# Window attention stack: loop turns of two tiles, feed-forward groups of 256 tokens, and the key projection in two halves

## The chip, the cores and the metric

The kernel runs on one core of one Trainium2 chip. The metric is the device time of one execution in microseconds; the time of a kernel is the median of several runs. The traces come from one profiled execution, and times in them count from its first instruction.

## The reference

A sequence of 2048 tokens of 128 channels passes through four blocks: a gated recurrent block, a stack of window attention and feed-forward (six layers), one full attention of 16 heads, and the same stack a second time. Only the two stacks are touched. The kernel takes them without batches, as one sequence. One layer computes, with weights of its own:

```python
# attention over windows of 32 tokens, each sees itself and the one before
h = shift_tokens(x)                      # half of the channels come from the token before
q, k, v = split(h @ Wqkv)                # 16 heads of 64
q, k = l2norm(q) * qs, l2norm(k) * ksc
q = q*cos*scale + rotate_half(q)*sin*scale
k = k*cos/scale + rotate_half(k)*sin/scale
x = x + local_attention(q, k, v) @ Wo    # sim*8, mask, softmax, times values
# feed-forward
h = shift_tokens(x)
xn = layernorm(h) * g + b
a, gate = split(xn @ W1 + b1)            # 341 each
x = x + (a * gelu(gate)) @ W2 + b2
```

## The kernel before

The stack keeps the residual as `hT`, channels on partitions and 2048 tokens along. Tokens are cut into tiles of 128, and tiles into groups of `GT` = 4, that is 512 tokens (`GW`). There are `NG` = 4 groups to a layer, and one turn of the innermost loop is one group. Each engine runs its own program, a loop over six layers and in it a loop over four turns (`tensor_turn`, `scalar_turn`, `vector_turn`, `gpsimd_turn`, `sync_turn`); inside a turn the tiles are written out one after another. The order of the work on each engine is that of the code. Engines meet at semaphores. `Signal` counts how often an event has happened since the start, and a wait for an event of a turn computes its count from the turn's number in registers; `settle` is a semaphore increment after some such waits.

The work of one tile is spread over several tiles' slots. In the slot of tile j TensorE transposes the probabilities of j (L814), transposes queries and keys of j+1 (L779), multiplies the probabilities of j with the values (`attend`, L829, 64x64 matmuls), transposes the context of j (L842), adds the mask (L793) and computes the scores of j+1 (L800), projects the context out (L850), and projects v, q and k of j+3 (L767). ScalarE computes the exponentials of j (L1033), squares q and k of j+2 (L1001), and copies what TensorE transposed out of PSUM (L1039 probabilities, L1025 queries, L1027 and L1028 keys, L1046 context) and the values of j+3 (L1014). VectorE multiplies q and k of j+2 with the rotary tables (L1169), sums their squares (L1175), divides the context (L1198), and shifts the scores by their maximum (L1180, L1183). GpSimd rotates and normalises (L1320, L1351). SyncE issues ten DMAs a tile that lay the values out for the 64x64 matmuls (`copy_values`, L715 to L718), and the loads of the next layer's weights at fixed places between them.

The feed-forward of a group follows in the next turns: the shifted residual is transposed twice (L858, for the statistics in slot 0 and for the normalisation in slot 1), the normalised tokens are transposed back in slot 2 (L864), the grow matmuls (L870, L871) and gelu and gate come in slot 3, and the shrink (L877) and the addition to the residual (L1246) in slot 0 of the turn after.

PSUM has three wide slots of two banks and two narrow banks. `psum_orders` lists their uses in the order of the program; each use takes the next slot in rotation, and `wait_room` makes TensorE wait until the use three places before (two for the narrow banks) has been read. The `preload_act_table_set` after the gelus and the first gelu each load ScalarE's function table anew, once in a turn.

## Time and profile before

| | |
|---|---|
| median of 3 runs | 6125.32 us |
| lowest, highest | 6122.82, 6141.59 us |
| the profiled execution's own time | 6130.4 us |
| its span, first to last instruction | 6128.6 us |
| TensorE busy | 5282.7 us (86%) |
| VectorE, ScalarE, GpSimd busy | 4332.3, 3710.0, 2448.9 us |
| mean granted TensorE clock | 0.965 of full speed |

The first stack lies at about 200 to 2130 us, the second at about 4150 to 6120 us. "Idle before" an instruction is the time its engine stood still in front of it, and the name behind the arrow is what ended that wait; "issue" means that the profile shows nothing that was waited for. Matmuls overlap, so the distance between two starts says more than one duration. PEld are TensorE's weight loads, PEldq the instructions that its sequencer handles alone.

### The profile page before, as it was taken

How to read it: one execution, taken by the hardware profiler on the slowest of the kernel's cores; microseconds unless marked ns; L12 is line 12 of the kernel's file. 1: busy time of each engine (PE TensorE's matmuls, PEld its weight loads, DVE VectorE, ACT ScalarE, POOL GpSimd, SP SyncE). 2: the span in 40 equal slices, each digit the busy share in tenths (PEclk: the TensorE clock that was granted, in tenths of full speed). 3: DMA queues.
4: the chain of work that ended last, by engine and by line, in shares of the span. 5: the costliest groups of instructions: out<-in, count | busy, mean ns of one | idle time of the engine just before them, and what ended most of it. 6: DMA issues, size and time to landing. Idle time of an engine off the chain costs nothing. (4 is left out here: it accounts for less than half of the span.)

```text
span 6128.6 us, 193615 instructions
## 1 busy us (share of the span) xinstructions
PE 5282.7 (86%) x74708; PEld 3783.6 (62%) x74756; DVE 4332.3 (71%) x5879; ACT 3710.0 (61%) x7309; POOL 2448.9 (40%) x2162
## 2 busy tenths in 40 slices
PE   3788888888888769999999999977888888888888
PEld 1455665656565457777777777765656555555555
DVE  4666766767676668888888888875666666666665
ACT  2455555555555457777777777764555555555554
POOL 0455555555555421021021021115555555555554
PEclk8899999999999989999999999988999999999999
DMA  0222222222222200000000000012222222222222
GB/s 27 64 58 73 58 68 57 71 61 71 59 71 55 66 3 3 1 3 3 1 3 3 1 3 1 1 39 53 67 60 57 66 58 70 55 70 58 68 59 64
DMA packets 192627, 265.59 MB, mean 43 GB/s; under 512 B 55586, under 2 KB 83400, under 8 KB 191560
## 3 DMA queue, kind: packets, MB, share of 16 engines
q1 hardware_dynamic: 191816, 253.30, 16.2%
q8 instruction: 689, 11.29, 0.8%
q14 instruction: 122, 1.00, 0.1%
HBM read 46.60 MB, written 1.05 MB: 8 GB/s over the span
## 5 line engine op out<-in xcount | busy, mean ns | idle before, releaser
L1320 POOL TENSOR_TENSOR f_qk<-f_prod 128x1024 f32<-128x1024 f32 x392 | 927.4, 2366 | 1096.6 <-DVE f_prod L1169 928.8
L767 PE MATMUL ps<-f_wqkv,f_xs 128*128 128x512 f32 x2376 | 1074.0, 598 | 29.3 <-ACT f_xs L984 18.6
L1169 DVE TENSOR_TENSOR f_prod<-ps,f_tab 128x2048 f32<-128x2048 f32 x392 | 888.1, 2286 | 55.5 <-ACT f_sq L1001 33.2
L1824 DVE TENSOR_REDUCE b_mx<-ps 128x1 f32<-128x512 f32 x1028 | 685.4, 688 | 191.1 <-PE ps L1553 185.0
L1700 ACT ACTIVATE b_p_hi<-ps 128x512 fp32r<-128x512 f32 x1024 | 614.4, 601 | 282.5 <-PE ps L1561 270.4
L1351 POOL TENSOR_TENSOR f_qk<-f_qk,f_stat 128x1024 f32<-128x1024 f32 x392 | 737.2, 1902 | 32.8 <-POOL f_stat L1344 32.8
L767 PEld LDWEIGHTS ps<-f_wqkv,f_xs 128*128 128x128 f32 x2376 | 437.5, 193 | 490.6 <-issue 478.5
L1819 DVE TENSOR_TENSOR b_p_lo<-ps,b_p_hi 128x512 fp32r<-128x512 f32 x1024 | 684.1, 683 | 53.8 <-ACT b_p_hi L1700 50.5
L1561 PE MATMUL ps<-ident,b_pr 128*128 128x128 f32 x4096 | 637.1, 278 | 87.2 <-DVE b_p_lo L1819 65.0
L1717 ACT ACTIVATE b_pr<-ps,b_nm 128x512 f32<-128x512 f32 x1024 | 699.6, 689 | 0.0
L1014 ACT ACTIVATE f_vtok<-ps 128x1024 f32<-128x1024 f32 x198 | 202.8, 1024 | 810.2 <-PE ps L767 507.1
L1190 DVE TENSOR_REDUCE f_rs<-f_pr 128x16 f32<-128x1024 f32 x192 | 234.2, 1220 | 639.7 <-ACT f_pr L1033 639.7
L1561 PEld LDWEIGHTS ps<-ident,b_pr 128*128 128x128 f32 x4096 | 471.9, 141 | 304.3 <-DVE b_p_lo L1819 256.6
L1573 PE MATMUL ps<-b_p_hi,b_v 128*128 128x256 f32 x2048 | 568.2, 309 | 1.4
L779 PE MATMUL ps<-ident,f_qk 128*128 128x128 f32 x3104 | 457.8, 295 | 126.5 <-ACT f_pT L1039 111.3
L1903 POOL TENSOR_TENSOR b_both<-b_qkv 128x1024 f32<-128x1024 f32 x36 | 68.2, 1895 | 1241.4 <-ACT b_qkv L1685 1241.4
L1573 PE MATMUL ps<-b_p_lo,b_v 128*128 128x256 f32 x2048 | 511.6, 282 | 0.0
L1552 PE MATMUL ps<-b_k_hi,b_q 128*128 128x512 f32 x1028 | 475.1, 462 | 21.8 <-ACT b_pr L1717 20.8
L779 PEld LDWEIGHTS ps<-ident,f_qk 128*128 128x128 f32 x3104 | 361.1, 150 | 194.1 <-issue 111.0
L1027 ACT ACTIVATE f_kT<-ps 128x512 f32<-128x512 f32 x388 | 232.1, 598 | 392.5 <-PE ps L779 392.5
L1175 DVE TENSOR_REDUCE f_stat<-f_sq 128x16 f32<-128x1024 f32 x392 | 465.9, 1209 | 0.0
L829 PE MATMUL ps<-f_vbd,f_pT 64*32 64x64 f32 x24576 | 317.0, 232 | 130.3 <-issue 130.3
(200 smaller groups left out, 10125.7 us busy)
## 6 DMA issues: line engine op xcount, KB each, us to landing
f_vbd<-f_vtok SPq DMA_DIRECT2D x1176, 128.0 KB
f_vbd<-f_vtok SPq DMA_DIRECT2D x784, 64.0 KB
f_wqkv<-in_Wqkv SPq DMA_DIRECT2D x42, 512.0 KB, 4.5
f_wo<-in_Wo SPq DMA_DIRECT2D x14, 512.0 KB, 5.2
f_w<-in_W SPq DMA_DIRECT2D x14, 341.0 KB
f_tabs<-in_tabs SPq DMA_DIRECT2D x2, 2048.0 KB
f_w<-in_W SPq DMA_DIRECT2D x28, 64.0 KB
b_w<-in_b_Wkv SPq DMA_DIRECT2D x18, 64.0 KB, 2.1
```

The source lines that it names most:

```text
L767: last = pe.matmul(dst[:, 512 * half:512 * half + 512], xs[:, j * P:(j + 1) * P], w, start=True, stop=True)
L779: last = pe.transpose(narrow_bank(use)[:, c * P:(c + 1) * P], src, ident[:])
L1169: v.tensor_tensor(prod[u][:], src.unsqueeze(2).broadcast_to([P, H, 2, DH]), tab[j % 2][:, u].unsqueeze(1).broadcast_to([P, H, 2, DH]), ALU ...
L1320: pool.tensor_tensor(qk[j % 2][u][:].rearrange("p h (s c) -> p h s c", s=2), plain, swapped, ALU.add) \
L1351: pool.tensor_tensor(dst[:], dst[:], st.unsqueeze(2).broadcast_to([P, H, DH]), ALU.mult) \
L1552: pe.matmul(ps[:, b, :], q2[:, i * P:(i + 1) * P], k_hi[:, 512 * b:512 * b + 512], start=True, stop=False)
L1561: last = pe.transpose(ps[:, PT_BANK + b % 2, k * P:(k + 1) * P], pr[i % 2][:, (KB * b + k) * P:(KB * b + k + 1) * P], ident[:])
L1573: last = pe.matmul(ps[:, C_BANK, 0:QG * P], v2[:, t, h2].rearrange("p r c -> p (r c)"), part[:, t].rearrange("p a b -> p (a b)"), start=(t ...
L1700: act.activation(p_hi[g % 2][:, KB * b:KB * b + KB, i % QG, :], ps[:, PT_BANK + b % 2, :].rearrange("p (a c) -> p a c", c=P), ACT.Copy) \
L1717: act.activation(pr[i % 2][:, 512 * b:512 * b + 512], ps[:, b, :], ACT.Exp, bias=nm[:, i % 2:i % 2 + 1], accum_out=rs[:, i // QG % 4, i % ...
L1819: v.tensor_tensor(p_lo[g % 2][where], ps[:, PT_BANK + b % 2, :].rearrange("p (a c) -> p a c", c=P), p_hi[g % 2][where].bitcast(F32), ALU.s ...
L1824: v.tensor_reduce(mx[:, i % 2, b:b + 1], ps[:, b, :], axis=AX.X, op=ALU.max).then_inc(bank_max.sem, 1)
```

## The change

A turn has two tiles (`GT` = 2), a group 256 tokens, and a layer eight turns; a tile's loop body is written out twice instead of four times. The steps on a tile stay the same, and q, k and v are still projected three tiles ahead.

- The feed-forward of a group now takes three turns instead of two (`LEAD` = 3). In each turn slot 0 has the shrink and the statistics, slot 1 the grow and the normalisation, each over 256 columns. The normalised tokens that slot 0 transposes back are those of the turn before. The two smaller grow outputs share one wide PSUM slot (`ff_bank`), and the transposed residual moves from a narrow bank to a wide slot.
- The projection of k is split in two halves of 512 columns. The first comes where it was, at the end of the slot; the second comes in the next slot, between the transposes of the probabilities and those of the queries. ScalarE squares k in two halves, one before and one after its copies of the probabilities.
- ScalarE copies the values after the exponentials instead of before them; VectorE has one order of its steps in all tiles (both products, division, both sums).
- SyncE's weight loads stand at other places: grow after both copies of turn 1, shrink after the first copies of turn 2, the projections in turn 6, output in turn 7.
- The function table is loaded twice in each turn, so twice as often. The end of the stack has one more group to finish.

The diff, cut to its core:

```diff
-GT = 4
+GT = 2
...
-SPACING = TURNS + 2
+LEAD = 3
+SPACING = TURNS + LEAD
...
-        wide += [("ctx", j, 0)]
-        if j == 0:
-            wide += [("y", 0, 0)]
-        if j == GT - 1:
-            wide += [("ff", c, 0) for c in range(3)]
         n, ahead = (j + 3) % GT, (j + 3) // GT
-        wide += [("s", soon, after), ("v", n, ahead), ("q", n, ahead), ("k", n, ahead)]
+        wide += [("ctx", j, 0)] + [[("y", 0, 0)], [("ff", 0, 0), ("ff", 1, 0)]][j]
+        wide += [("s", soon, after), ("ln", j, 0), ("v", n, ahead), ("q", n, ahead), ("k", n, ahead)]
         narrow += halves("pT", j) + halves("qT", soon, after) + halves("kT", soon, after) + halves("cT", j)
-        narrow += [("o", j, 0)] + [[("ln", 0, 0)], [("ln", 1, 0)], halves("xn", 0), []][j]
+        narrow += [("o", j, 0)] + [halves("xn", 0), []][j]
...
     def sync_turn(sp, turn, layer, g):
-        if g == 1:
+        copy_values(sp, turn + 1, 0)
+        if g == 2:
             y_ps.wait(sp, turn, 0)
             settle(sp)
             load_shrink(sp, layer)
-        copy_values(sp, turn, 2)
-        if g == NG - 1:
-            for u in (2, 0, 1):
-                proj.wait(sp, turn, 3 * (GT - 1) + (u + 1) % 3)
+        if g == NG - 2:
+            for u, n in ((2, 0), (0, 1), (1, 3)):
+                proj.wait(sp, turn + 1, 4 * (GT - 1) + n)
                 settle(sp)
                 load_projection(sp, u, (layer + 1) % DEPTH)
-        copy_values(sp, turn, 3)
-        copy_values(sp, turn + 1, 0)
-        if g == 0:
+        copy_values(sp, turn + 1, 1)
+        if g == 1:
             ff_ps.wait(sp, turn, 2)
             settle(sp)
             load_grow(sp, layer)
-        copy_values(sp, turn + 1, 1)
...
+    def ff_bank(c, m):
+        return wide_slot(("ff", c // 2))[0:m, 2 * GW * (c % 2):2 * GW * (c % 2 + 1)]
...
     def tensor_turn(pe, turn, step, layer, g):
             transpose_probabilities(pe, turn, j)
+            project(pe, turn + 1, j, "k", 1)
             transpose_qk(pe, after, soon, 0)
...
-            if j < 2:
-                wait_room(pe, turn, ("ln", j))
-                transpose_residual(pe, turn, j)
-            n, ahead = (j + 3) % GT, turn + (j + 3) // GT
+            wait_room(pe, turn, ("ln", j))
+            transpose_residual(pe, turn, j)
             if j == 1:
                 xs_sb.wait(pe, ahead, 0)
             for what in "vqk":
...
-                if j == 2 and what == "k":
+                if j == 0 and what == "q":
                     for half in range(2):
                         wait_room(pe, turn, ("xn", half))
                         transpose_normed(pe, turn, half)
-                project(pe, ahead, n, what)
+                project(pe, ahead, n, what, 0 if what == "k" else None)
...
     def scalar_turn(act, turn, step, g):
             exponentials(act, turn, j)
-            square_of(act, ahead, n, 0)
-            if j == GT - 1:
+            store_v(act, turn + 1, j)
+            if j == 1:
                 store_normed(act, turn, layer_of_ff(step))
-            if j in (0, GT - 1):
-                square_of(act, ahead, n, 1)
-                store_probabilities(act, turn, j)
-            else:
-                store_probabilities(act, turn, j)
-                square_of(act, ahead, n, 1)
+            square_of(act, turn + 1, j, 0)
+            square_of(act, turn + 1, j, 1, 0)
+            store_probabilities(act, turn, j)
+            square_of(act, turn + 1, j, 1, 1)
...
-            if j == GT - 1:
+            else:
                 for c in range(3):
                     gelu(act, turn, layer_of_ff(step), c)
                 act.preload_act_table_set("natural_log_exp_and_others")
             store_context(act, turn, j)
             if j == 1:
-                shift_into_projection(act, turn + 1, (g + 1) % NG)
-            guess_norms(act, ahead, n)
-            store_v(act, third, last)
+                shift_into_projection(act, turn + 2, (g + 2) % NG)
+            guess_norms(act, turn + 1, j)
...
     def vector_turn(v, turn, step, g):
             sum_up(v, turn, j)
-            products(v, ahead, n, 0)
-            if j in (0, GT - 1):
-                products(v, ahead, n, 1)
-                divide(v, turn, j)
-                norms(v, ahead, n, 0)
+            products(v, turn + 1, j, 0)
+            products(v, turn + 1, j, 1)
+            divide(v, turn, j)
+            norms(v, turn + 1, j, 0)
+            norms(v, turn + 1, j, 1)
+            if j == 0:
+                add_ff(v, turn, group_of_y(step), layer_of_y(step), turn - 1)
             else:
...
             shift_scores(v, after, soon)
             add_attention(v, turn, j, g * GW + j * P)
```

## Rows read from the trace of the kernel before

**Rows 1.** The page of the whole execution: busy us (share of the span) xinstructions.

```profile
PE 5282.7 (86%) x74708; PEld 3783.6 (62%) x74756; DVE 4332.3 (71%) x5879; ACT 3710.0 (61%) x7309; POOL 2448.9 (40%) x2162
```

**Rows 2.** Stage table, 23 turns of each stack: us, each engine's busy us, clock, DMA.

```profile
227.90:2038.40 1810.50, 1592.64 (x29946) 1079.95 (x29951) 1233.83 (x1289) 1030.42 (x1772) 987.17 (x966) 0.98 0.25 63
4180.90:6029.30 1848.40, 1603.54 (x29936) 1087.29 (x29950) 1233.82 (x1288) 1032.23 (x1772) 986.69 (x966) 0.97 0.24 62
```

**Rows 3.** TensorE's waits in the first stack: us in total, times, longest.

```profile
PE ps L779 <- ACT f_pT L1039: 52.8, 90, 1.1
PE ps L829 <- issue: 41.9, 23, 2.2
PE ps L800 <- issue: 36.4, 23, 2.1
PE ps L814 <- ACT f_pr L1033: 32.8, 12, 3.1
PE ps L842 <- ACT f_kT L1028: 24.1, 46, 1.2
```

**Rows 4.** TensorE's waits in the second stack.

```profile
PE ps L829 <- issue: 81.1, 46, 2.4
...
PE ps L800 <- issue: 35.0, 23, 2.0
PE ps L814 <- ACT f_pr L1033: 31.8, 12, 3.3
```

**Rows 5.** Stage table, one turn of the first stack without a disturbance.

```profile
1010.90:1086.70 75.80, 67.87 (x1302) 45.91 (x1302) 53.62 (x57) 44.69 (x77) 42.92 (x42) 1.00 0.23 58
```

**Rows 6.** Loop branches (ns least/median/most); instruction queues in 23 turns (count, MB).

```profile
L750 PEldq COMPARE_BRANCH  x48: 82/3438/4235, 289.0 to 6092.6; - x48
...
L750 PEldq COMPARE_BRANCH  x1: 3329/3329/3329, 1082.2 to 1082.2; - x1
...
L965 ACTq COMPARE_BRANCH  x48: 40/45/50, 294.1 to 6094.0; - x48
...
q8 instruction: 276, 4.52, 1.1%
q14 instruction: 4, 0.03, 0.0%
```

**Rows 7.** Timeline of TensorE in that turn: start, us, instruction [idle before it].

```profile
1010.98 1.04 PE L814 MATMUL ps<-ident,f_pr 128*128 128x128 f32 x8
...
1049.56 1.51 PE L829 MATMUL ps<-f_vbd,f_pT 64*32 64x64 f32 x128
...
1070.26 0.33 PE L829 MATMUL ps<-f_vbd,f_pT 64*32 64x64 f32 x11 [1.61 <-issue]
...
1071.45 1.02 PE L870 MATMUL ps<-f_xnT,f_w 128*128 128x512 f32 x2
...
1076.60 1.04 PE L842 MATMUL ps<-ident,f_cn 128*128 128x128 f32 x8
...
1078.00 1.48 PE L800 MATMUL ps<-f_kT,f_qT 64*32 64x64 f32 x128
1079.73 2.02 PE L850 MATMUL ps<-f_cT,f_wo 128*128 128x128 f32 x16 [0.25 <-ACT f_cT L1046]
...
1086.74 1.04 PE L814 MATMUL ps<-ident,f_pr 128*128 128x128 f32 x8
```

**Rows 8.** Timeline of ScalarE in that turn.

```profile
1060.90 1.02 ACT L1014 ACTIVATE f_vtok<-ps 128x1024 f32<-128x1024 f32 x1 [2.78 <-DMA f_vbd<-f_vtok]
...
1073.54 1.28 ACT L1065 ACT_TABLE_LOAD   x1 [0.72 <-PE ps L871]
1074.83 1.26 ACT L1065 ACTIVATE f_gl<-ps,f_vecs 128x512 f32<-128x512 f32 x2
...
1078.99 1.08 ACT L1046 ACTIVATE f_cT<-ps 128x512 f32<-128x512 f32 x2
```

**Rows 9.** The page's groups: a product of keys or queries with the tables.

```profile
L1169 DVE TENSOR_TENSOR f_prod<-ps,f_tab 128x2048 f32<-128x2048 f32 x392 | 888.1, 2286 | 55.5 <-ACT f_sq L1001 33.2
```

More of the change, by code:

```diff
@@ L738, in tensor @@
         for j in range(2):
-            for what in "vqk":
-                project(pe, base, j, what)
+            project(pe, base, j, "v")
+            project(pe, base, j, "q")
+            for half in range(2):
+                project(pe, base, j, "k", half)
             prod_sb.wait(pe, base, 2 * j + 1)
@@ L746, in tensor @@
         scores(pe, base, 0, 0)
-        for what in "vqk":
-            project(pe, base, 2, what)
+        xs_sb.wait(pe, base + 1, 0)
+        project(pe, base + 1, 0, "v")
+        project(pe, base + 1, 0, "q")
+        project(pe, base + 1, 0, "k", 0)
         with pe.Fori(0, DEPTH) as layer:
@@ L752, in tensor, with project @@
         tensor_rest(pe)
-        x2.wait(pe, end + 1, 0)
+        x2.wait(pe, end + 2, 0)
         transpose_tiles(pe, ps, lambda t: hT[:, t * P:(t + 1) * P], ident, range(4), back_ps)
-    def project(pe, turn, j, what):
-        wait_room(pe, turn, (what, j))
+    def project(pe, turn, j, what, part=None):
+        if part != 1:
+            wait_room(pe, turn, (what, j))
         dst = wide_slot((what, j))
-        for half in range(2):
+        for half in (0, 1) if part is None else (part,):
             if what == "v":
@@ L857, in transpose_residual @@
         for j in range(GT):
-            last = pe.transpose(narrow_bank(("ln", again))[:, j * P:(j + 1) * P], xf[:, j * P:(j + 1) * P], ident[:])
+            last = pe.transpose(wide_slot(("ln", again))[:, j * P:(j + 1) * P], xf[:, j * P:(j + 1) * P], ident[:])
         last.then_inc(ln_ps.sem, 1)
     def transpose_normed(pe, turn, half):
-        xn_sb.wait(pe, turn, 0)
-        for j in range(2):
-            last = pe.transpose(narrow_bank(("xn", half))[:, j * P:(j + 1) * P], xn[:, 2 * half + j, :], ident[:])
-        last.then_inc(xn_ps.sem, 1)
+        xn_sb.wait(pe, turn, -1)
+        pe.transpose(narrow_bank(("xn", half))[:, 0:P], xn[:, half, :], ident[:]).then_inc(xn_ps.sem, 1)
+    def ff_bank(c, m):
+        return wide_slot(("ff", c // 2))[0:m, 2 * GW * (c % 2):2 * GW * (c % 2 + 1)]
     def grow(pe, turn, c):
         o, m = FCH[c]
-        dst = wide_slot(("ff", c))
-        pe.matmul(dst[0:m, 0:GW], w1[:, FF + o:FF + o + m], xnT[:], start=True, stop=True)
-        pe.matmul(dst[0:m, GW:2 * GW], w1[:, o:o + m], xnT[:], start=True, stop=True) \
+        dst = ff_bank(c, m)
+        pe.matmul(dst[:, 0:GW], w1[:, FF + o:FF + o + m], xnT[:], start=True, stop=True)
+        pe.matmul(dst[:, GW:2 * GW], w1[:, o:o + m], xnT[:], start=True, stop=True) \
             .then_inc(ff_ps.sem, 1)
@@ L884, in tensor_turn @@
             soon, after = (j + 1) % GT, turn + (j + 1) // GT
+            n, ahead = (j + 3) % GT, turn + (j + 3) // GT
             transpose_probabilities(pe, turn, j)
+            project(pe, turn + 1, j, "k", 1)
             transpose_qk(pe, after, soon, 0)
@@ L929, in tensor_rest @@
         pe.wait_ge(w2_ld, (nth + 1) * LOADS * 48)
+        pe.wait_ge(w1_ld, (nth + 1) * LOADS * 16)
         shrink(pe, end)
         transpose_residual(pe, end, 0)
+        for half in range(2):
+            transpose_normed(pe, end, half)
         bn_done.wait(pe, end, 0)
         transpose_residual(pe, end, 1)
-        for half in range(2):
-            transpose_normed(pe, end, half)
         xnT_sb.wait(pe, end, 1)
-        pe.wait_ge(w1_ld, (nth + 1) * LOADS * 16)
+        xn_sb.wait(pe, end, 0)
         x2.wait(pe, end, 0)
@@ L942, in tensor_rest @@
         shrink(pe, end + 1)
+        for half in range(2):
+            transpose_normed(pe, end + 1, half)
+        xnT_sb.wait(pe, end + 1, 1)
+        x2.wait(pe, end + 1, 0)
+        for c in range(3):
+            grow(pe, end + 1, c)
+        u_sb.wait(pe, end + 1, 2)
+        shrink(pe, end + 2)
     def scalar(act):
@@ L967, in scalar @@
         shift_into_ff(act, end, NG - 1)
-        store_normed(act, end, DEPTH)
-        for c in range(3):
-            gelu(act, end, DEPTH, c)
+        for turn in (end, end + 1):
+            store_normed(act, turn, DEPTH)
+            for c in range(3):
+                gelu(act, turn, DEPTH, c)
     def shift(act, turn, group, dst, moved, ready):
@@ L1011, in store_v @@
     def store_v(act, turn, j):
-        proj.wait(act, turn, 3 * j)
+        proj.wait(act, turn, 4 * j)
         v_copied(act, turn, j)
@@ L1164, in products @@
         tab_sb.wait(v, turn, j)
-        proj.wait(v, turn, 3 * j + 1 + u)
+        proj.wait(v, turn, 4 * j + 1 + 2 * u)
         rotated.wait(v, turn, 2 * j + u - 2)
@@ L1228, in normalise_tokens @@
         mv_done.wait(v, turn, 0)
-        xn_ps.wait(v, turn, -1)
+        xn_ps.wait(v, turn, 1)
         for j in range(GT):
```

119 lines of the change are left out of this document (56 added, 63 removed).

## The prediction

> **What bounds the kernel now.** I read the page's busy shares first: TensorE is busy for 5282.7 of 6128.6 us [rows 1]. The change touches only the two window stacks, so the second view is the stage table of their loops, cut from one feed-forward addition to the same one 23 turns later. The turns take (1810.5 + 1848.4) / 46 = 79.5 us, TensorE is busy for (1592.6 + 1603.5) / 46 = 69.5 of it, VectorE for 53.6, ScalarE for 44.8 and GpSimd for 42.9; TensorE's granted clock averages 0.98 and 0.97 of its upper level of 2.4 GHz [rows 2]. TensorE is the bound, and the 10 us in which it stands still are what can be won. The third view, who TensorE waited for, splits these: the copy of the transposed probabilities (52.8 us in the first stack), no visible releaser inside the dense 64x64 matmuls of the scores and of the values (78.3 and 116.1 us in the two stacks), the exponentials (32.8 and 31.8 us, 12 times each) and the copy of the transposed keys (24.1 us) [rows 3, 4]. The fourth is one turn without a disturbance, at full clock: 75.8 us, 67.9 of them busy [rows 5].
>
> **The loop turn.** A turn of four tiles holds 1302 matmuls and as many weight loads [rows 5]. Its 276 instruction fetches in 23 turns are 12 a turn, of 16.4 KB each [rows 6]. So all of TensorE's loop body is fetched anew in each turn. The branch at its end takes 3438 ns; ScalarE's takes 45 ns, and the other instruction queue fetched four times in 23 turns, so the shorter bodies of the other engines stay where they are [rows 6]. In the clean turn TensorE's branch is read at 1082.2 [rows 6], 4.5 us before the next turn's first matmul, and so costs nothing there. This I take for the cause of the waits without a releaser: the 64x64 matmuls drain a page of instructions in about 1.5 us (128 matmuls with 128 loads), a fetch takes about the 3.4 us of the branch, and the stall is what is left (1.61 us at 1070.26) [rows 6, 7]. Of the 1302 matmuls 30 belong to the feed-forward; a new turn has 636 + 24 = 660, so 1320 instructions with the loads, and at most 12 x 256 / 2 = 1536 and a few with waits and register work: 6 or 7 pages instead of 12. Whether that stays resident no row can show, since TensorE runs no loop so short. Bounds: nothing of the 194.4 us [rows 3, 4] goes, or all of it. I take all, because every loop in the trace shorter than the new one is resident and its branch is cheap; the nearest row on the other side has twice the length.
> The Trainium skill (Runtime: NRT & Kernel Launch, "Instruction fetch mechanics") gives TensorE an instruction memory of 128 KiB, 2048 instructions, refilled in blocks of 256. By it the new body fits and the old one does not, which agrees with the 12 fetches and leads to the same value. The same section speaks against the change in its next lines: a taken branch outside a window of two pages must wait for its page. That would leave every stall and double the jumps; it is the first rival below.
>
> **The half key projection.** TensorE transposes the probabilities, then wants the bank that ScalarE is still copying: 0.59 us on average over 90 times [rows 3]. The new order puts two matmul passes of 512 columns (12 such passes take 1076.60 - 1071.45 = 5.15 us in the grow [rows 7], so 0.86) between them. It is work moved, not added. ScalarE copies a bank in about 0.6 us, two in 1.08 [rows 8]; it ends about 0.8 us after the transposes, so the wait goes, but only just. ScalarE has the other half's square in front of these copies; where the values' copy is held back by its DMAs (2.78 us at 1060.90 [rows 8]), the wait comes back with 0.2 to 0.3 us. I keep 0.1 a turn. VectorE's product of the keys now needs the square of a half that is finished 1.8 us into the tile (transposes 1.0 [rows 7], half projection 0.86): square at 2.5 us, product of 2.29 us [rows 9] at 4.9, division of the context at 6.1. TensorE wants it at 6.5 us: 1.8, then transposes, values and transposes in 3.4 (estimates from the starts in the clean turn, where the same three take 3.0 to 3.4 without a wait), shrink 1.3 (in the grow's tile at 7.8). Covered, by 0.4 us in the first tile; if this cover went, its price is that of the delay, once a turn.
>
> **Feed-forward in each second tile.** Shrink and grow with half the columns: 18 passes, the same columns in total over two turns, 5.15 / 2 = 2.6 us for a grow and 1.3 for a shrink. The key copies' wait (0.52 us, 46 times in 23 turns [rows 3]) falls in tiles without feed-forward; every tile now has some there, so it goes. What is late next is ScalarE in the grow's tile, since the two table loads come twice as often (1.28 us each [rows 8]): from the start of the grow the key copies end at 1.4 us, table 2.7, three gelus of 256 columns at about 0.42 (two of 512 take 1.26 [rows 8]) 4.0, table 5.2, first context copy 5.8. TensorE arrives at grow 2.6 + context transposes and masks 1.4 + scores 1.5 [rows 7] = 5.5. It waits 0.3 us a turn, where it waited 0.25 in four tiles [rows 7]. The shift into the projection is done 1.9 us after that copy, TensorE comes to it 2.1 after it. The rest of ScalarE's additions (narrow instructions, tables) is 5 to 6 us in four tiles on 44.7 [rows 5] and stays beside TensorE.
>
> **Waits and queues that move.** The exponentials now stand ahead of the values' copy. Before, that copy waited for DMAs held up behind a weight load, and the exponentials behind it: 24 waits of up to 3.3 us, 64.6 us [rows 3, 4]. On SyncE's queue the load of the grow weights now follows both copies of its turn, and the loads of the shrink and projection weights wait for matmuls that are done before the next attend, which the next copies want anyway; its ten DMAs a tile are the same. So no copy is queued behind a late wait, and the 64.6 us go. The copies' own latency stays: 9.8 us from the end of the attend to the values' copy [rows 7, 8]. The room of the first value projection now hangs on the feed-forward addition (about 9 us into the tile, wanted at 11.5), that of the last key projection on the normalised tokens (14.3, wanted at 16.6): covered.
>
> **The sum.** The clean turn's busy 67.9 us halves to 34.0 a turn of two tiles. With 0.3 + 0.1 us of waits it is 34.4. Against 79.5 / 2 = 39.8 that is 5.37 us in each of 96 turns: 515. The old mean holds busy time inflated by a low clock (69.5 against 67.9 [rows 2, 5]), which followed the stalls; I give back 20 us for what stays of it, and 10 for the second start-up shift and one more serial feed-forward group at the end of each stack (between nothing, since each group is half as wide, and some 30: shrink 1.3, grow 2.6, table and gelus 2.5, the rest of that chain as much again, in each stack). Against the profiled execution's 6130.4 us (5 us over the median of the runs): 6130.4 - 515 + 30 = **5645 us**. If the busy time also loses the stretch of transposes that waited in their middle (0.5 us a turn), 5597; with the ends free, 5570.
>
> **The rivals.** *The body is not resident.* For it: the stalls mean that a page is asked for only shortly before it is read, and no row shows that TensorE keeps the pages it has used. Then the 194.4 us in 46 turns stay, 2.1 us in each new turn, 203 us. The jump's 3.4 us were hidden; with the late wait for the normalised tokens before it some 0.7 us come out, 67 us. The low clock stays, 77 instead of 20. Together 5645 + 203 + 67 + 57 = 5972. *Only one stack is resident,* by how its pages fall (the two stacks differ now too, 41.9 and 81.1 us at one line [rows 3, 4]): 5810. *A residency, but a chain I have put at covered is late* by 1 to 2 us a turn (context division, shift, products): 5740 to 5840. *Slower:* the body is not resident and the jump is exposed whole. In the last tile the key projection waits for the normalised tokens; if TensorE's sequencer stops at this wait instead of queueing it, the branch is read only then, and its fetch of 3.4 us and that of the page behind it, some 5.4 us in all, follow once in two tiles instead of hidden once in four. 5972 + 96 x (5.4 - 0.7) + 77 for the clock = 6500. It decides from an exposed 2.4 us a turn, where 5972 becomes 6130. Against it: before the present branch there are rooms of the same kind, and it is read 4.5 us ahead.
>
> **How the numbers follow.** Resident in both stacks 0.55; not resident 0.25; one stack 0.06; resident with a late chain 0.08; slower 0.06. The prediction is the first case's, with 5570 to 5740 as its own range. The whole range goes up to the second case, 5570 to 5990, leaving out the slower case and the ends. A difference of 0.3% (18 us) is about what a measurement of this kernel can tell. All cases but the last are faster by more: faster 0.93, within 0.3% 0.01, slower 0.06.
>
> **What would show it.** The branch of TensorE's loop at some 80 ns instead of 3438, and near to no instruction fetches in the loops, would show residency; waits without releaser in the score and value matmuls would then be gone. The half projection: the wait of the query and key transposes for the probabilities' copy from 53 us a stack to under 15. The order of exponentials: no wait of 2 to 3 us before the probabilities' transposes. The grow's tile: a wait of about 0.3 us of the output projection for the context copy, once a turn. The turn at 34.4 us, the clock at 0.98 or higher in the stacks. Wrong it would be if the branch stays at 3.4 us, or if a new wait of over 1 us a turn stands on the context division, the products or the shift.

## The result and the profile after

The changed kernel takes 5545.67 us (median of 4 runs, 5542.89 to 5550.73) against 6124.07 us for the kernel before. The ratio is 0.905, with a 95% interval of 0.903 to 0.907. The forecast was 5645 us with a range of 5570 to 5990, so the direction was right, the time 99 us too high, and the range's low end 24 us above the result. The profiled execution took 5546.02 us.

From the page of the changed kernel, the busy line (as [rows 1]) and the instruction queue of TensorE (packets, MB, share):

```profile
PE 5142.9 (93%) x75644; PEld 3903.1 (70%) x75644; DVE 4342.7 (78%) x6069; ACT 4001.1 (72%) x8339; POOL 2482.2 (45%) x2258
...
q8 instruction: 127, 2.08, 0.2%
```

TensorE is busy 139.8 us less than before, although it has 936 matmuls more; the other 445 us of the shorter span were idle time. Before, TensorE's queue fetched 276 times in 23 turns [rows 6]; now it fetches 127 times in the whole program. The branch at the end of TensorE's loop (ns least/median/most) answers to the first of [rows 6]:

```profile
L749 PEldq COMPARE_BRANCH  x96: 78/211/267, 247.6 to 5513.6; - x96
```

It has gone from 3438 to 211 ns. The stage table of some 46 turns of the first stack and of one turn (columns as in [rows 2, 5]), and TensorE's waits in the first of these stretches, all of them (as [rows 3]):

```profile
252.00:1800.00 1548.00, 1532.65 (x30347) 1138.27 (x30346) 1238.60 (x1379) 1167.12 (x2250) 999.76 (x1012) 1.00 0.28 72
...
1008.83:1042.57 33.74, 33.40 (x661) 24.78 (x660) 26.96 (x30) 25.44 (x50) 21.79 (x22) 1.00 0.30 78
```

```profile
PE ps L850 <- issue: 7.9, 28, 0.3
PE ps L850 <- ACT f_cT L1063: 5.0, 18, 0.3
```

A turn of two tiles takes 33.73 us where half an old turn took 39.8 on average. From one grow to the next it is 33.70 to 33.81 us in every turn of both stacks but one of 33.54. Before, one turn in each layer of the first stack took 83.6 to 86.5 us, measured the same way, and the others 75.2 to 78.6. Nothing that comes once a layer (a weight load, a late copy) shows any more. Of the five kinds of waits of [rows 3] none is left. One small wait of 0.28 us a turn stands before the output projection. The granted clock is 1.00 of the upper level in this stretch, where [rows 2] had 0.98 and 0.97.

The timeline of TensorE in that turn, parts that answer to [rows 7]:

```profile
1008.83 1.04 PE L814 MATMUL ps<-ident,f_pr 128*128 128x128 f32 x8
1009.70 1.02 PE L767 MATMUL ps<-f_wqkv,f_xs 128*128 128x512 f32 x2
...
1017.88 1.71 PE L800 MATMUL ps<-f_kT,f_qT 64*32 64x64 f32 x128
1019.88 2.02 PE L850 MATMUL ps<-f_cT,f_wo 128*128 128x128 f32 x16 [0.29 <-issue]
1021.74 0.38 PE L858 MATMUL ps<-ident,f_xf 128*128 128x128 f32 x2
1022.08 4.55 PE L767 MATMUL ps<-f_wqkv,f_xs 128*128 128x512 f32 x10
```

And of ScalarE in the grow's slot, as [rows 8]:

```profile
1015.34 1.28 ACT L1082 ACT_TABLE_LOAD   x1
1016.64 1.20 ACT L1082 ACTIVATE f_gl<-ps,f_vecs 128x256 f32<-128x256 f32 x3
1017.85 1.28 ACT L1103 ACT_TABLE_LOAD   x1
1019.14 1.08 ACT L1063 ACTIVATE f_cT<-ps 128x512 f32<-128x512 f32 x2
```

The half projection (L767 at 1009.70, two matmuls) lies where the wait for the probabilities' copy was. ScalarE works without a gap from the key copies through both table loads to the context copy, and TensorE reaches L850 0.29 us before it can go on. The profile puts that wait down to "issue" 28 times and to the context copy 18 times; it is the same wait. Between L858 and the value projection behind it lie 0.34 us, elsewhere 0.21: the shifted columns come just as late.

### The profile page after: what moved, and what is told of

It is laid out like the page before. It is cut to its first block and busy times, and to the rows that moved or that the text cites. A ratio compares the mean times of both kernels' runs of the same rounds, so it can differ in the third digit from the quotient of the medians.

```text
span 5544.1 us, 201581 instructions
## 1 busy us (share of the span) xinstructions
PE 5142.9 (93%) x75644; PEld 3903.1 (70%) x75644; DVE 4342.7 (78%) x6069; ACT 4001.1 (72%) x8339; POOL 2482.2 (45%) x2258
## 3 DMA queue, kind: packets, MB, share of 16 engines
HBM read 46.60 MB, written 1.05 MB: 9 GB/s over the span
## 5 line engine op out<-in xcount | busy, mean ns | idle before, releaser
L767 PE MATMUL ps<-f_wqkv,f_xs 128*128 128x512 f32 x2372 | 1119.0, 602 | 26.2 <-ACT f_xs L996 15.6
L767 PEld LDWEIGHTS ps<-f_wqkv,f_xs 128*128 128x128 f32 x2372 | 416.2, 192 | 388.7 <-issue 375.1
L1016 ACT ACTIVATE f_sq<-ps 128x512 f32<-128x512 f32 x784 | 426.5, 599 | 71.4 <-PE ps L767 56.5
L779 PE MATMUL ps<-ident,f_qk 128*128 128x128 f32 x3104 | 416.7, 278 | 18.6 <-DVE f_prod L1182 10.5
L850 PE MATMUL ps<-f_cT,f_wo 128*128 128x128 f32 x3072 | 388.3, 280 | 32.2 <-issue 17.6
L1050 ACT ACTIVATE f_pr<-f_pr 128x1024 f32<-128x1024 f32 x192 | 203.0, 1058 | 295.0 <-DVE f_pr L1196 295.0
```

The costliest lines, as they stand in the source:

```text
L767: last = pe.matmul(dst[:, 512 * half:512 * half + 512], xs[:, j * P:(j + 1) * P], w, start=True, stop=True)
L779: last = pe.transpose(narrow_bank(use)[:, c * P:(c + 1) * P], src, ident[:])
L850: last = pe.matmul(narrow_bank(("o", j))[:, 0:P], wo[:, hp, :], cT[:, hp, :], start=(hp == 0), stop=(hp == HP - 1))
```

## Experiments

In each, "the changed kernel" is that of 5545.67 us. Ratios are against runs of the kernel before on the same chip.

### The long loop back, nothing else

```diff
-            with pe.Fori(0, NG) as g:
-                tensor_turn(pe, base + layer * NG + g, layer * NG + g, layer, g)
+            with pe.Fori(0, NG // 2) as pair:
+                for r in range(2):
+                    g = 2 * pair + r
+                    tensor_turn(pe, base + layer * NG + g, layer * NG + g, layer, g)
```

> The changed kernel with TensorE's inner loop written out twice (two turns of two tiles to a pass, half as many passes); the order of all work and the other engines stay. It undoes only the shortness of the body. Theory (the short body stays resident, and fetches caused the waits without a releaser): TensorE's loop branch goes back to about 3.4 us, the instruction queue to 11 or 12 fetches a pass (some 570 more in all), waits of 1.5 to 2.2 us return inside the 64x64 matmuls, 2.1 us for each two tiles on average: 5546 + 203 = 5750, up to 5830 with the low clock that follows the stalls. Rival (the new order of work covered or removed them, the length is indifferent): within 10 us of 5546.

Measured: 5764.38 us (5756.86 to 5768.9), ratio 0.941 [0.939, 0.942]. That is 219 us more than the changed kernel, with every matmul in the same order. Its instruction queue, branch and waits in the same stretch:

```profile
q8 instruction: 709, 11.62, 0.8%
...
L749 PEldq COMPARE_BRANCH  x48: 82/3546/4975, 282.8 to 5731.5; - x48
```

```profile
PE ps L831 <- issue: 38.8, 22, 2.2
PE ps L873 <- issue: 20.8, 21, 2.5
PE ps L816 <- issue: 18.0, 22, 2.2
```

The 582 fetches more are 12.1 for each of 48 turns of four tiles, as before. With them the branch of 3.5 us and the waits without a releaser come back, 77.6 us in some 22 turns. They stand not only in the 64x64 matmuls (L831) but at the first matmul behind them (L873), and 22 times at the turn's first transposes (L816). The matmuls and their order are the same, so it is the length of TensorE's loop body that makes these waits.

### How long a body stays

Three kernels make the body longer by whole steps of 128 matmuls and 128 weight loads: the value matmuls are issued twice in one slot (p1), twice in both (p2), three times in one and twice in the other (p3).

```diff
-        for hp in range(HP):
-            if hp % 4 == 0:
+        for rep in range((2, 1)[j]):
+          for hp in range(HP):
+            if rep == 0 and hp % 4 == 0:
```

> The changed kernel with the 64 value matmuls of slot 0 issued twice (the second time with the same result), so 256 instructions more in TensorE's body and 1.43 us more work a turn. A question of size: how long may a body be and stay resident. From the recorded instructions the changed body is about 6.2 blocks of 256, this one 7.2. If it is resident: 5546 + 137 = 5683, the loop branch at 0.2 us and 127 instruction fetches in all, as in the changed kernel. If the limit lies below: about 800 fetches, the branch at 3.5 us and 5900.

> The same with the value matmuls three times in slot 0 and twice in slot 1: 768 instructions more, about 9.2 blocks, and 4.3 us more work a turn. If the limit lies at 8 blocks (2048 instructions, as the Trainium skill's page Runtime: NRT & Kernel Launch has it): at least 860 fetches more, the branch at 3.4 to 3.6 us, and stalls on top of the work, 5546 + 412 + 200 or more = 6160 and over. If the limit lies between this and the 11 to 12 blocks of the body before: 5958.

> The changed kernel, value matmuls of both slots issued twice (256 matmuls and 256 weight loads more in a turn), which makes TensorE's loop body about 8.2 blocks of 256 instructions. 7.2 blocks stayed resident (5667.6 us, branch 211 ns), 9.2 did not (7107 us, branch 3.5 us). If the limit lies above 8.2: 5668 + about 120 = 5790, 129 instruction fetches in the whole run, branch 0.2 us. If it lies at 8 blocks: about 970 fetches (9 a turn), branch 3.4 us, 6300 to 6700 us. I take the second.

Measured, one execution each: p1 5667.63 us, p2 6604.71 us, p3 7106.92 us. The instruction queue and the branch of p1 and of p2, and the queue of p3, in this order:

```profile
q8 instruction: 129, 2.11, 0.2%
...
L749 PEldq COMPARE_BRANCH  x96: 78/211/261, 250.5 to 5635.3; - x96
```

```profile
q8 instruction: 977, 16.01, 1.0%
...
L749 PEldq COMPARE_BRANCH  x96: 82/3493/3924, 255.9 to 6572.6; - x96
```

```profile
q8 instruction: 1073, 17.58, 1.1%
```

From p2 to p3 the 256 instructions more are 96 fetches more in 96 turns: one fetch is a block of 256 instructions. Counted turn by turn over the first 20 turns, p2 fetches 9 blocks in each and p3 10, the changed kernel and p1 none after the first turn. So the changed kernel's turn, 512 instructions shorter than p2's, touches 7 blocks and p1's 8, and both stay. In whole programs this fits too: 127 less a first loading of 7 in each stack leaves 113 fetches outside the loops, and 113 + 96 x 9 = 977, 113 + 96 x 10 = 1073, 113 + 2 x 8 = 129. Eight touched blocks stay and nine do not. The body itself can be shorter than the blocks that it touches, since it need not begin at a block's edge. The Trainium skill (Runtime: NRT & Kernel Launch, "Instruction fetch mechanics") gives 2048 instructions, eight blocks, and these runs agree. Its two-page window for a taken branch they contradict: the branch that goes back over 7 blocks takes 211 ns, and no block is fetched for it.

What lies behind the limit was far dearer than in the last experiment: from p1 to p2 the time grows by 937 us for work that cost 122 us from the changed kernel to p1. The trace of p3 shows where, TensorE's timeline and then the stage table of two stretches in it:

```profile
1046.73 1.47 PE L830 MATMUL ps<-f_vbd,f_pT 64*32 64x64 f32 x128 [1.89 <-issue]
1050.47 0.80 PE L830 MATMUL ps<-f_vbd,f_pT 64*32 64x64 f32 x34 [2.27 <-issue]
1051.20 1.97 PE L779 MATMUL ps<-ident,f_qk 128*128 128x128 f32 x8
```

```profile
1044.00:1051.00 7.00, 2.83 (x247) 2.50 (x230) 0.56 (x1) 0.00 (x0) 3.17 (x3) 0.80 0.02 5
1051.00:1055.20 4.20, 4.20 (x31) 3.62 (x16) 3.48 (x3) 2.61 (x7) 0.06 (x1) 0.52 0.29 66
```

A block with 128 of these matmuls is worked off in 1.47 us and the next arrives 3.74 us after it began (1046.73 to 1050.47). So a run of three times 128 stalls at each block. TensorE worked 2.83 of 7 us there, and then the granted clock fell to 0.52, about the lower level of 1.2 GHz: the eight transposes at 1051.20 take 1.97 us instead of the 1.04 of the changed kernel.

### The key projection in one piece

```diff
             transpose_probabilities(pe, turn, j)
-            project(pe, turn + 1, j, "k", 1)
             transpose_qk(pe, after, soon, 0)
```

(and both halves at the end of the slot)

> The changed kernel with both halves of the key projection at the end of the slot, none between the transposes; ScalarE's two squares stay where they are. Theory (the half covers the copy of the probabilities): the wait of 0.59 us a tile comes back, 192 x 0.59 = 113 us, 5660; with what the waiting transposes stretch up to 5690. Rival (the exponentials and copies now come early enough that TensorE finds the bank free without it): 5546 to 5560.

Measured: 5648.2 us (5646.78 to 5648.52), ratio 0.922 [0.920, 0.923], 102.5 us more, near the theory's 113 and far from the rival. One turn, the wait in 252:1800, and one place of the timeline:

```profile
1015.03:1049.81 34.78, 33.86 (x662) 24.81 (x660) 27.14 (x31) 25.42 (x50) 21.77 (x23) 1.00 0.29 75
```

```profile
PE ps L780 <- ACT f_pT L1060: 26.4, 89, 0.3
```

```profile
1031.64 1.04 PE L815 MATMUL ps<-ident,f_pr 128*128 128x128 f32 x8
1033.02 1.06 PE L780 MATMUL ps<-ident,f_qk 128*128 128x128 f32 x8 [0.34 <-ACT f_pT L1060]
```

The sum nearly holds, but not its parts. The turn is 1.05 us longer, and the profile shows only 0.6 of that as idle: 0.30 before each of two transposes. The other 0.46 us is busy time (33.86 against 33.40) for the same number of matmuls. Between the starts of L815 and L780 lie 1.38 us. In the changed kernel eight transposes take 1.04, but the next matmul starts 0.87 us after their start (1008.83 to 1009.70), since it begins before they have drained. A wait takes away this overlap too, and the profile counts that as busy. The forecast's busy time contained it: before, two waits of 0.59 us in each two tiles stood here, with the lost overlap beside them, and halving the old turn's busy time kept that loss.

### The values' copy first again

```diff
             exponentials(act, turn, j)
-            store_v(act, turn + 1, j)
...
             guess_norms(act, turn + 1, j)
+            store_v(act, turn + 1 + (j + 1) // GT, (j + 1) % GT)
```

> The changed kernel with ScalarE's copy of the values ahead of the exponentials again, as in the kernel before; SyncE's weight loads keep their new places. Theory (the order is what took away the 24 waits for the exponentials): the values' copy ends about 15 us into a slot when its DMAs land 9.8 us after the attend, the exponentials at 16, TensorE wants them at 16.0 in slot 0: 0.2 to 1 us a turn, 5565 to 5640, with a wait of the probabilities' transposes for the exponentials. Rival (the new places of the loads on SyncE's queue took them away): the order costs nothing, 5541 to 5556.

Measured: 5688.64 us (5686.19 to 5689.5), ratio 0.928 [0.927, 0.930]: 143 us more, above all that was expected. The waits in 252:1800, with the old 0.28 before L850 unchanged:

```profile
PE ps L842 <- DVE f_cn L1212: 23.7, 44, 0.5
PE ps L779 <- ACT f_pT L1057: 16.3, 44, 0.4
```

TensorE's probability transposes never wait for the exponentials, as the rival says, but VectorE does. Its timeline in this kernel, and then in the changed one, from the sum of the exponentials to the context division:

```profile
1027.28 1.22 DVE L1204 TENSOR_REDUCE f_rs<-f_pr 128x16 f32<-128x1024 f32 x1 [3.25 <-ACT f_pr L1051]
...
1028.94 4.49 DVE L1183 TENSOR_TENSOR f_prod<-ps,f_tab 128x2048 f32<-128x2048 f32 x2 [0.16 <-issue]
1033.35 1.21 DVE L1212 TENSOR_TENSOR f_cn<-ps,f_rs 128x1024 f32<-128x1024 f32 x1
```

```profile
1023.70 1.22 DVE L1203 TENSOR_REDUCE f_rs<-f_pr 128x16 f32<-128x1024 f32 x1 [0.71 <-ACT f_pr L1050]
...
1026.93 4.49 DVE L1182 TENSOR_TENSOR f_prod<-ps,f_tab 128x2048 f32<-128x2048 f32 x2 [1.72 <-ACT f_sq L1016]
1031.33 1.22 DVE L1211 TENSOR_TENSOR f_cn<-ps,f_rs 128x1024 f32<-128x1024 f32 x1
```

With the values' copy in front, the exponentials wait for the value projection as well, and VectorE stands 3.25 us before the sum instead of 0.71. It eats the 1.72 us that it had left before the products, and the division comes late once in each turn, by 0.54 us for TensorE. The forecast had put the cover of this division at 0.4 us, counting from the late square; here it is the exponentials that use it up. A turn takes 35.17 us, 1.44 more, of which 0.9 are the two waits. Some 0.46 would be the overlap that two waits take along (0.23 each, last experiment), which is an estimate; the small rest was not followed up.

### The exponentials first in the kernel before

```diff
             exponentials(act, turn, j)
+            store_v(act, ahead, n)
...
-            store_v(act, third, last)
```

> The kernel before with one edit of the change: ScalarE copies the values after the exponentials, not before. Theory (the order holds up the exponentials behind the values' DMAs): the 24 waits for the exponentials (64.6 us) go, 6124 - 65 = 6060, or 6045 with the low clock that follows them. Rival (the held-up copy then delays the squares, products and the context division by the same time): over 6100, with new waits of the context transposes.

Measured: 6093.42 us (6084.13 to 6098.62), ratio 0.994 [0.991, 0.996]: 39 us won, between the theory's 65 and the rival, whose waits for the context division do not appear. In the stretch of [rows 3]:

```profile
PE ps L779 <- ACT f_pT L1038: 79.0, 93, 3.3
```

The 12 waits for the exponentials, 32.8 us in this stack, are gone. But 26 us of waits for the probabilities' copy have come instead, now up to 3.3 us long: the values' copy is held by its DMAs as ever, and what stands behind it now is that copy. The order alone moves the wait; what holds the copy up has to go.

### SyncE's loads at their old places

```diff
-        copy_values(sp, turn + 1, 0)
         if g == 2:
             y_ps.wait(sp, turn, 0)
             settle(sp)
             load_shrink(sp, layer)
+        copy_values(sp, turn + 1, 0)
+        if g == 1:
+            ff_ps.wait(sp, turn, 2)
+            settle(sp)
+            load_grow(sp, layer)
...
         copy_values(sp, turn + 1, 1)
-        if g == 1:
-            ff_ps.wait(sp, turn, 2)
-            settle(sp)
-            load_grow(sp, layer)
```

> The changed kernel with SyncE's two feed-forward loads back at the places they had: the shrink load (which waits for the shrink matmuls) ahead of both copies of its turn, the grow load (which waits for the grow matmuls) between the two copies. Each of them comes once a layer, 24 times in all. Theory: the values' copy of one tile in each of these turns is held behind the late wait, and with it ScalarE's copies of the probabilities; by before's 24 waits of 2.7 us (64.6 us in all) this gives 5546 + 65 = 5611, 5590 to 5630, with waits of the key and query transposes for f_pT of 2 to 3 us, at most one or two a layer. Rival: what removed these waits was the exponentials standing first, and the loads' places do nothing: 5546 +- 5, no wait over 0.5 us. The part of before's time that the three undone parts left open (213 us) would then be something else.

Measured: 5587.42 us (5584.09 to 5591.78), ratio 0.911 [0.909, 0.913], that is 42 us more, between the theory's 65 and the rival's 0. SyncE's timeline (L677 is the load of the shrink weights), ScalarE's, then TensorE's at the same place (its view ends after six of the eight matmuls):

```profile
1108.08 1.33 SPq L677 DMA_DIRECT2D f_w<-in_W  x3
```

```profile
1113.14 1.06 ACT L1050 ACTIVATE f_pr<-f_pr 128x1024 f32<-128x1024 f32 x1 [2.25 <-DVE f_pr L1196]
1117.89 1.02 ACT L1031 ACTIVATE f_vtok<-ps 128x1024 f32<-128x1024 f32 x1 [3.69 <-DMA f_vbd<-f_vtok]
```

```profile
1119.40 0.85 PE L814 MATMUL ps<-ident,f_pr 128*128 128x128 f32 x6 [2.10 <-ACT f_xnT L1074]
```

SyncE stands at the shrink matmuls' semaphore until 1108.08 with a tile's copies queued behind it (the first of them goes out at 1109.78), and ScalarE waits 3.69 us for these copies. The exponentials got away ahead of this wait. The copy of the normalised tokens (L1074), which comes after it, did not, and TensorE waits 2.1 us before the probabilities' transposes, because that copy still holds their bank. The grow load holds a copy in each layer as well: in the whole program the values' copy waits for its DMAs 24 times, 70.3 us in all, against 2 times in the changed kernel. But that one comes a tile earlier (at 1099.89), where no copy of normalised tokens follows: ScalarE waits 2.35 us for it, and TensorE only 0.40 us for the probabilities' copy. So of two held copies a layer one costs TensorE 2 us, at a place that the theory did not name, and the waits for f_pT stay at 0.5 us or less. From one grow to the next, one turn in eight takes 37.0 to 37.2 us, one of them 38.6, and the others 33.73; the excess sums to 42 us in both stacks.

### The key projection split in the kernel before

```diff
             transpose_probabilities(pe, turn, j)
+            project(pe, turn + (j + 2) // GT, (j + 2) % GT, "k", 1)
...
-                project(pe, ahead, n, what)
+                project(pe, ahead, n, what, 0 if what == "k" else None)
```

> The kernel before with one edit of the change: the key projection in two halves around the transposes of the probabilities, with ScalarE's square in two halves. Theory (the half covers the copy of the probabilities): the waits of 52.8 and 53.5 us go, 6124 - 106 = 6018, or 6000 with the stretch of the waiting transposes. Rival (VectorE's product of the keys becomes later by the half and the context division with it, in the tiles without feed-forward): over 6080, with waits of the context transposes for the division.

Measured: 6080.21 us (6075.33 to 6089.12), ratio 0.991 [0.989, 0.994]: 54 us won, half of the 102.5 that the same part is worth in the changed kernel, and just at the rival's 6080. Its waits in the stretch of [rows 3]:

```profile
PE ps L818 <- ACT f_pr L1043: 42.6, 12, 4.0
...
PE ps L846 <- DVE f_cn L1205: 29.5, 41, 0.8
PE ps L818 <- ACT f_xnT L1067: 25.5, 23, 2.2
```

The 52.8 us for the probabilities' copy are gone altogether. In their place stands the context division, 41 times, as the rival says, and the waits for the exponentials and the tokens' copy have grown. But it is not the late product of the keys that the rival names, since the division stands ahead of that product in these tiles. Ahead of a late division VectorE's timeline is this:

```profile
1023.33 1.22 DVE L1197 TENSOR_REDUCE f_rs<-f_pr 128x16 f32<-128x1024 f32 x1 [3.10 <-ACT f_pr L1043]
...
1028.32 1.22 DVE L1205 TENSOR_TENSOR f_cn<-ps,f_rs 128x1024 f32<-128x1024 f32 x1
```

Between these two it never stands still. It is late because the exponentials are, which here still follow the values' copy: the same chain as in the kernel with the values' copy first. By this reading the split is worth its 102.5 us only with the exponentials in front; the kernel before with both edits, which would show it, was not run.

### The parts together

The long loop, the whole key projection and the values' copy first, undone at once:

> The changed kernel with the three edits of the runs before undone together: TensorE's body written out twice, the key projection whole, the values' copy first. What stays of the change is the feed-forward in each second tile and SyncE's places. If the three add, 5546 + 219 + 102 + 143 = 6010, and feed-forward and SyncE's places are worth the 115 us up to 6124. If one covers the other (a fetch stall gives ScalarE and VectorE time to catch up), 5880 to 5960.

Measured: 5911.75 us (5909.49 to 5913.54), ratio 0.964 [0.962, 0.966]. That is 366 us more than the changed kernel, where the single ones sum to 464 (219 + 102 + 143), so one covers the other, as the expectation's second case says. The wait for the probabilities' copy in 252:1800, where the whole key projection alone had 26.4 us:

```profile
PE ps L782 <- ACT f_pT L1063: 33.1, 83, 1.2
```

So 98 us of the three overlap. The context division has gone from the list of waits. TensorE again waits ahead of it, for fetches and for the probabilities' copy, which would give VectorE the time to catch up; this is argued from the list and no run isolates it.

With SyncE's loads at their old places as well ("the last one" in its text is the kernel with these loads alone):

> As the last one with the long TensorE loop, the whole key projection and the values' copy first, all undone together (5911.75 us without the two loads' old places). Theory: the held copies now delay the exponentials themselves, as in before: 5912 + 65 = 5977, 5950 to 6000, with waits of the probabilities' transposes for f_pr of about 3 us, up to two a layer. What then still lies between it and before (some 147 us) is the feed-forward in every second slot. Rival: overlap with the fetch stalls eats part of it: 5930.

Measured: 5983.59 us (5973.93 to 5990.6), ratio 0.975 [0.973, 0.978], as expected. TensorE's waits before the probabilities' transposes:

```profile
PE ps L817 <- ACT f_xnT L1081: 13.3, 5, 3.0
PE ps L817 <- ACT f_pr L1057: 12.1, 5, 2.7
```

Now each layer has two waits of 2.5 us or so, and with the values' copy first one of them is a wait for the exponentials again, 5 in this stretch where [rows 3] has 12. The loads' places are worth 72 us here and 42 alone. What remains between this kernel and the one before, 6132 - 5984 = some 149 us, belongs to the parts that were not undone, among them the feed-forward in each second slot, ScalarE's square of k in two halves and VectorE's one order of steps. The key copies' waits, which are absent here, were 24.1 us in a stack [rows 3], some 50 in all. No run tells the other 100 apart.

### Without the function tables

The gate's gelu is replaced by an exponential and the preload behind it taken out, so both table loads of a turn are left out. The three exponentials of a turn are no shorter than the gelus (0.47 us each in both traces).

> The changed kernel with the gelu replaced by an exponential, which lies in the table that is loaded anyway, and without the load after it: the two table loads of each turn (2.56 us on ScalarE) are left out, and the output is another. Theory (ScalarE in the grow's slot is the only thing TensorE still waits for): the wait of 0.28 us a turn before the output projection goes, 27 us, 5519. Rival (the wait has another cause, or the next one takes its place): 5540 to 5550.

Measured: 5496.87 us (5495.3 to 5497.84), ratio 0.897 [0.896, 0.899]: 49 us less. No wait of TensorE is left in 252:1800, and the turn takes 33.22 us. The gain is 0.51 us a turn where the wait shown was 0.28. From the starts of L800 to L850 the grow's slot takes 1.68 us instead of 2.00, and from L858 to the projection 0.21 instead of 0.34. The rest stands in the ten projection matmuls behind it, which take 4.30 us up to the next transposes instead of 4.39 (the output projection itself takes 0.03 more).

### A version with both waits moved

Theory: ScalarE is late by this much only at two places, so TensorE's residual transposes could fill the first (e5), and the shift into the projection could come ahead of the table loads for the second (e7).

```diff
+            if j == 1:
+                wait_room(pe, turn, ("ln", j))
+                transpose_residual(pe, turn, j)
             project_out(pe, turn, j)
```

```diff
             store_transposed(act, after, soon, 0)
+            if j == 1:
+                shift_into_projection(act, turn + 2, (g + 2) % NG)
             store_transposed(act, after, soon, 1)
```

> The changed kernel with the two transposes of the shifted residual of slot 1 ahead of the output projection instead of behind it (0.22 us of work that has long been ready). Leaving out the table loads gave 49 us, 0.51 us a turn, where the wait in the trace is 0.28. Theory (the wait is for the context copy behind the table load, and any ready work put in front of it is free): 0.22 us a turn, 21 us, 5525. Rival (the wait costs by its restart, which stays): 5540 to 5546.

> The changed kernel with ScalarE's shift into the projection moved up in slot 1, between the copies of the queries and of the keys, where ScalarE stands idle for 1.37 us. Moving the residual transposes forward left the turn at 33.73 us, and the value projection of slot 1 starts 0.1 us behind the work before it in both. Theory (two things are due at once in slot 1: the context copy costs 0.28 us and the shift, 0.5 us behind its end for TensorE's register work, holds the value projection): this edit alone gives 0 to 0.25 us a turn, 5522 to 5546. Rival (only the context copy's wait counts): no change, 5541 to 5551.

> Both: the shift moved up and the residual transposes ahead of the output projection. Theory: with the shift out of the way the 0.22 us of ready work now covers the context copy's wait: 0.4 to 0.5 us a turn as without the table loads, 5498 to 5508. Rival (the turn is held by something else that ends at the same time): over 5530.

Measured: e5 5544.66 us (5543.94 to 5550.57), ratio 0.904 [0.902, 0.906], no change. e7 5541.22 us (5537.97 to 5543.46), 4 us less, with a turn of 33.66 us. Both together 5518.88 us (5517.83 to 5523.59), ratio 0.899 [0.898, 0.901], 27 us less, which lies between the theory's 5508 and the rival's 5530. The waits of e5 and of e7 in 252:1800, one line each:

```profile
PE ps L767 <- issue: 7.8, 46, 0.2
```

```profile
PE ps L850 <- ACT f_cT L1063: 19.3, 46, 0.5
```

Each edit alone only moved the wait to the other place. e5 let TensorE reach the projection earlier, whose columns were no earlier. e7 had the columns early, but put 1.3 us of ScalarE's shift in front of the context copy, and the wait before L850 grew from 0.28 to 0.42. Only together do they win more than 4 us, and the turn takes 33.44 us: faster than both kernels, 605 us under the one before.

The trace of both together says why it was less than forecast. No wait of over 0.15 us, the least that the list shows, is left, but the output projection still starts 0.75 us behind the start of the context copy (1016.13 and 1016.88), as it does in the changed kernel (0.74). And that copy starts 2.80 us behind the context transposes instead of 2.65, since ScalarE has the shift in front of it.

## Why the prediction missed low, by its own steps

**The loop turn.** Right: the body stays, the 194 us of waits without a releaser go, and undoing this alone costs 219 us. The 6 or 7 blocks that were counted are 7, one under the most that stayed. The first rival, a body that is not resident, did not come: the branch takes 211 ns.

**The half key projection.** The wait went; the 0.1 us a turn kept for its return was not needed. It is worth 102.5 us here, but the step counted only the idle time of the rows, 0.59 a tile. The overlap lost at each wait is the step that failed, and its term the first mis-sized one: busy time was put at 34.0 us a turn and measured 33.40, which is 58 us in 96 turns. The experiment with the whole projection shows 0.46 of these 0.6 as busy time that waits make. No run tells the other 0.14 apart. The forecast had seen such a part, written 0.5 us a turn and 5597, and left it beside the sum instead of in it.

**Feed-forward in each second tile.** The key copies' wait is gone, and the new wait before the output projection was forecast at 0.3 and measured 0.28. Right in place and size. The shift, put at covered, was not quite: it binds at the same time, by 0.13 us.

**Waits and queues that move.** The 64.6 us went, but for two reasons that this step took as one. The order alone turned them into waits for the probabilities' copy. With the loads at their new places (worth 42 to 72 us) no copy is held up. The order does a third thing that the step did not name: without it VectorE gets the exponentials so late that TensorE waits 0.54 us a turn for the context division. In the kernel before, the split brings half of its gain with such waits in the list.

**The sum.** Per turn 34.4 was forecast and 33.73 measured: 0.67 x 96 = 64 us, 58 of busy time and the rest in waits. The 20 us added for a low clock were wrong, for the clock in the turns is 1.00. The ends were put at +10 and came to 6130.4 - 96 x (39.77 - 33.73) - 5546.0 = 4.6 us of gain, so 15 us. 64 + 20 + 15 = 99.

**The range.** Its low end was the sum with the named leftovers taken off: 48 us of overlap, 20 of clock and 10 of ends, 5567. All three did go, and then some: another 10 us of busy time (0.1 a turn), 7 of waits, 5 of ends. That the first two went together was no chance, since both were leftovers of waits and stalls that the same text forecast to vanish. Of the ends no run shows why they came out shorter. A low end that is itself a sum of best guesses has no room beneath it.

## What to carry to other kernels

Count the instructions of TensorE's loop body, weight loads included. A body that touched 8 blocks of 256 stayed, and one that touched 9 was fetched anew in each turn, at a branch of 3.5 us and stalls in the dense runs of small matmuls. Unrolling less was worth 219 us here, more than either reordering alone. A wait of TensorE costs its idle time and the overlap of two instruction groups besides, here 0.23 us each, and this the profile counts as busy. Where two places wait for one late engine, an edit for one of them shows nothing; try them together, and undo parts both singly and together before a gain is given to one of them.

## What the runs showed of the hardware

The price of a body that does not stay depends on what it holds: 2.3 us for each two tiles in the first experiment, where a dense run has 128 matmuls, against (937 - 122) / 96 = 8.5 us in p2, where each slot has a run of 256. That the length of the runs makes the difference is read from p3's timeline; no run varies it alone. I had expected p3 at 6160 us or a little more, and it took 7107. The step is sharp, too: between p1 and p2 lies one block.

ScalarE's table load takes 1.28 us, and the next instruction starts right behind it (1015.34, 1016.64). Without the two of them a turn is 0.5 us shorter, although ScalarE is busy for only 25.4 of its 33.7 us.
